# Combining the two expert rows of each token on POOL and DVE instead of on DVE alone, in a graph-transformer kernel

### Which function is being tuned?

```python
probs = jax.nn.softmax(xf @ gate_w + gate_b, axis=-1)
top2_vals, top2_idx = jax.lax.top_k(probs, 2)
cw = zeros((N, 8)).at[arange(N)[:, None], top2_idx].add(top2_vals)
# over the experts: acc + cw[:, e][:, None] * (gelu(xf @ W1[e] + b1[e]) @ W2[e] + b2[e])
x = x + ffn(layernorm(x))
xn = layernorm(x)
# layer 1, graph convolution
summed = segment_sum(xn[src], dst)
out = concatenate([xn, summed / maximum(deg, 1)]) @ weight
```

### Which lines change?

POOL multiplies the first row block by its weight in place and adds it to `z`, and DVE adds the second block as before once POOL has counted up `z_half`. SP issues both loads of a tile, and the ring holds eight tiles. A table store now stands 15 tiles behind the loads in SP's order, in place of 11. One count of a semaphore elsewhere (`chunk_landed`) follows from the reassigned semaphores.

```diff
@@ -118,7 +118,8 @@
 
 T_MOE = NT
 TURN_LAG = 8
-TABLE_LAG = 11
+TABLE_LAG = 15
+CG_RING = 8
 X_FROM = 8
 ACT_GO = 2 + MH
 T_L1 = T_MOE + NT
@@ -429,7 +430,7 @@
     be5 = [sb("be50", [BR, 2, D], R32, s78)]
     acc1 = sb("acc1", [TP, NT + 1, D], F32, s78)
     s7k = ExitStack()
-    cg = sb("cg", [P, 8, D], F32, s7k)
+    cg = sb("cg", [P, 2 * CG_RING, D], F32, s7k)
     s7k.close()
     x_rows = sb("x_rows", [P, UB, UG, 2 * D], R32, s78)
     idx1 = sb("idx1", [P, UC], I32, s78)
@@ -572,7 +573,7 @@
     def chunk_landed(k):
 
         b = k % (UB * UG)
-        return s[f"rw{b}"], (8 * NUN + 16 * len(range(b, NT, 4)) if b < 4 else past.get(f"rw{b}", 0)) + 16 * (k // (UB * UG) + 1)
+        return s[f"rw{b}"], (8 * NUN if b < 4 else past.get(f"rw{b}", 0)) + 16 * (k // (UB * UG) + 1)
 
     def chunk_used(k):
 
@@ -645,8 +646,8 @@
                             ("cg_ld0", "w1_ld", 48 + 4 * NCG), ("cg_ld1", "w2_ld", 64 + 4 * NCG), ("cg_ld2", "msg_ld1", 4 * NCG), ("cg_ld3", "xin_ld", 32 * NG),
                             ("rw5", "gat0", 16 * GC * NCG + 16 * NUN), ("rw6", "gat1", 16 * GC * NCG + 16 * NUN), ("ch_used", "bc_ps", NL * NG),
                             ("yo_st0", "rw0", 0), ("yo_st1", "rw1", 0), ("yo_st2", "rw2", 0), ("yo_st3", "rw3", 0),
-                            ("cg2_ld0", "rw0", 8 * NUN), ("cg2_ld1", "rw1", 8 * NUN), ("cg2_ld2", "rw2", 8 * NUN), ("cg2_ld3", "rw3", 8 * NUN),
-                            ("cg_used", "d_add", GT * NL * NG), ("tr_hi", "q_hi", 3 * NG * NL)):
+                            ("cg_ld4", "wq_ld", 160), ("cg_ld5", "bo_ld", 160), ("cg_ld6", "wvo_ld", 160), ("cg_ld7", "sm_ld", 352 + 32 * NL),
+                            ("cg_used", "d_add", GT * NL * NG), ("z_half", "h_rs", 2 * NG * NL), ("tr_hi", "q_hi", 3 * NG * NL)):
         s[new], past[new] = s[old], value
 
     block = ctx.enter_context(nc.Block())
@@ -724,7 +725,12 @@
 
     def cg_rows(t, k):
 
-        return cg[:, t % 4 * 2 + k, :]
+        return cg[:, t % CG_RING * 2 + k, :]
+
+    def cg_landed(t):
+
+        name = f"cg_ld{t % CG_RING}"
+        return s[name], past[name] + 32 * (t // CG_RING + 1)
 
     y_banks = [[pa[:, 0], pa[:, 1]], [pa[:, 2], pg[:, 0]]]
 
@@ -963,9 +969,10 @@
         p7(bs2[:, 1, :], a["L1_gnn_bias"].rearrange("(o n) -> o n", o=1).to_broadcast([TP, D]))
         def token_rows(t):
 
-            if t >= 4:
-                sp.wait_ge(s["cg_used"], past["cg_used"] + t - 3)
-            sp.dma_start(cg_rows(t, 0)[0:TP], ytok[t * TP:(t + 1) * TP, :]).then_inc(s[f"cg_ld{t % 4}"], 16)
+            if t >= CG_RING:
+                sp.wait_ge(s["cg_used"], past["cg_used"] + t - CG_RING + 1)
+            for k in range(2):
+                sp.dma_start(cg_rows(t, k)[0:TP], ytok[k * N + t * TP:k * N + (t + 1) * TP, :]).then_inc(cg_landed(t)[0], 16)
 
         for i in range(4):
             sp.wait_ge(s[f"yo_st{i}"], past[f"yo_st{i}"] + 16 * (NUN // 2))
@@ -1197,9 +1204,10 @@
         for i in range(4):
             pool.wait_ge(s[f"yo_st{i}"], past[f"yo_st{i}"] + 16 * (NUN // 2))
         for t in range(NT):
-            if t >= 4:
-                pool.wait_ge(s["cg_used"], past["cg_used"] + t - 3)
-            pool.dma_start(cg_rows(t, 1)[0:TP], ytok[N + t * TP:N + (t + 1) * TP, :]).then_inc(s[f"cg2_ld{t % 4}"], 16)
+            rows = cg_rows(t, 0)[0:TP]
+            pool.wait_ge(*cg_landed(t))
+            me.link(pool, nc.gpsimd.tensor_tensor(rows, rows, m12[:, 0, t:t + 1].to_broadcast([TP, D]), ALU.mult))
+            nc.gpsimd.tensor_tensor(z[:, t, :], z[:, t, :], rows, ALU.add).then_inc(s["z_half"], 1)
         with pool.If(rest_flag(pool) == 1):
             for j in range(GT):
                 pool.wait_ge(s[f"t1_st{j}"], 32 * NG)
@@ -3579,9 +3587,7 @@
             before = (g - 1) * GT
             for j in range(GT):
                 t = g * GT + j
-                dve.wait_ge(s[f"cg_ld{t % 4}"], past[f"cg_ld{t % 4}"] + 16 * (t // 4 + 1))
-                me.link(dve, nc.vector.scalar_tensor_tensor(zt(t), cg_rows(t, 0)[0:TP], m12[:, 0, t:t + 1], zt(t), ALU.mult, ALU.add))
-                dve.wait_ge(s[f"cg2_ld{t % 4}"], past[f"cg2_ld{t % 4}"] + 16 * (t // 4 + 1))
+                dve.wait_ge(s["z_half"], past["z_half"] + t + 1)
                 nc.vector.scalar_tensor_tensor(zt(t), cg_rows(t, 1)[0:TP], m12[:, 1, t:t + 1], zt(t), ALU.mult, ALU.add).then_inc(s["cg_used"], 1)
                 if g and j == 0:
                     row_scales(g - 1)
```

### What did one profiled run look like?

How to read it: one execution, slowest core, us unless ns; L and a number is a source line. 1 busy time by engine, 2 the same in 40 slices (tenths; PEclk the granted TensorE clock), 3 DMA queues, 4 the chain that set the end, 5 groups by cost and what they waited for, 6 DMA issues and landing times. The chain is left out here.

```text
span 2634.2 us, 47751 instructions
## 1 busy us (share of the span) xinstructions
PE 2351.9 (89%) x16285; PEld 2200.1 (84%) x16285; DVE 1827.9 (69%) x4659; ACT 1401.6 (53%) x3080; POOL 1273.5 (48%) x1451
## 2 busy tenths in 40 slices
PE   7788999899989999899789999957887999799988
PEld 6668999899979998899678989956776899699978
DVE  6566787687767777665776656556867677777665
ACT  4334556456555565455664344444344666566667
POOL 1203555254515543465787356633666566566610
PEclk9989999999999999999997799977989999999999
DMA  5111111111121112122443354545664466367621
GB/s 117 48 33 39 48 42 52 55 52 42 44 65 42 48 41 65 35 57 57 125 115 90 111 167 154 159 120 174 175 171 124 144 194 207 116 189 207 190 67 58
DMA packets 157181, 266.11 MB, mean 101 GB/s; under 512 B 40186, under 2 KB 101539, under 8 KB 156812
## 3 DMA queue, kind: packets, MB, share of 16 engines
q0 software_dynamic: 51504, 150.65, 20.8%
q1 hardware_dynamic: 105436, 112.38, 14.2%
HBM read 226.12 MB, written 36.83 MB: 100 GB/s over the span
## 5 line engine op out<-in xcount | busy, mean ns | idle before, releaser
L1048 POOL DMA_INDIRECT gat<-table,srcT x400 | 407.6, 1019 | 343.2 <-DVE m L3006 196.6
L1222 POOL DMA_INDIRECT x_rows<-table,srcT x392 | 405.1, 1034 | 249.6 <-issue 88.0
L681 PE MATMUL pa<-w,act 128*125 128x256 f32 x2400 | 359.7, 288 | 15.7 <-DVE act L2763 13.9
L681 PE MATMUL pb<-hT,w 128*128 128x378 f32 (+1 forms) x1920 | 337.8, 312 | 6.1 <-ACT gf L2139 4.9
L681 PEld LDWEIGHTS pa<-w,act 128*125 128x125 f32 x2400 | 314.9, 187 | 20.7 <-DVE act L2763 18.2
L681 PEld LDWEIGHTS pb<-hT,w 128*128 128x128 f32 x1920 | 287.9, 190 | 9.4 <-issue 3.5
L2763 DVE TENSOR_TENSOR act<-gf,act 128x378 fp32r<-128x378 f32 (+1 forms) x320 | 154.0, 483 | 107.2 <-ACT act L2142 64.2
L2139 ACT ACTIVATE gf<-pb,b1s 128x378 f32<-128x378 f32 (+1 forms) x320 | 165.6, 518 | 115.5 <-PE pb L681 99.4
L681 PE MATMUL pa<-fw,actb 128*125 128x256 f32 x1200 | 171.5, 284 | 12.9 <-DVE actb L3793 8.7
L2448 ACT ACTIVATE gf<-pb,bne 128x378 f32<-128x378 f32 (+1 forms) x215 | 130.1, 605 | 81.9 <-PE pb L681 37.9
L681 PEld LDWEIGHTS pa<-fw,actb 128*125 128x125 f32 x1200 | 152.5, 186 | 21.3 <-DVE actb L3793 16.0
(11 more groups left out here) (557 smaller groups left out, 5998.8 us busy)
## 6 DMA issues: line engine op xcount, KB each, us to landing
e<-in_L_ffn_W_dram SPq DMA_DIRECT2D x40, 512.0 KB, 5.3
spill<-m SPq DMA_DIRECT2D x80, 170.0 KB
msg<-spill SPq DMA_DIRECT2D x40, 340.0 KB
fraw<-in_L_ffn_W_dram SPq DMA_DIRECT2D x48, 256.0 KB
w1r<-in_L_mix_W_dram SPq DMA_DIRECT2D x7, 1024.0 KB, 4.9
gat<-table,srcT POOLq DMA_INDIRECT x400
x_rows<-table,srcT POOLq DMA_INDIRECT x392
fraw<-in_L_ffn_Wo_dram SPq DMA_DIRECT2D x24, 256.0 KB
```

The lines of the kernel that those rows point to most:

```text
L681: mm = nc.tensor.matmul(ps, lhs(l), rhs(r), start=first and n == 0, stop=last and n == 2)
L1048: pool.indirect_dma_start(out=gat[:, i % 2, c, :], out_offset=None, in_=table0, in_offset=bass.IndirectOffsetOnAxis(ap=srcT[:, i * GC + c: ...
L1222: pool.indirect_dma_start(out=x_rows[:, n % UB, c, :].bitcast(F32), out_offset=None, in_=table1, in_offset=bass.IndirectOffsetOnAxis(ap=sr ...
```

### How long did it take before?

| | us |
|---|---|
| median of three runs | 2636.8 |
| profiled execution | 2635.96 |
| its span | 2634.2 |
| DVE, first combine starts (L3583) | 1746.92 |
| last store into the table waited for in the chain of waits, from to | 1814.71, 1817.31 |
| PE busy, 1780 to 1790 | 6.58 |
| DVE busy, 1780 to 1790 | 9.21 |
| ACT busy, 1780 to 1790 | 5.54 |
| POOL busy, 1780 to 1790 | 2.60 |
| granted TensorE clock, 1780 to 1790, of 1 | 0.82 |
| granted TensorE clock, 1790 to 1801, of 1 | 0.54 |

### What did the forecast say?

DVE was taken to set the pace between the last scatter and the table's last store, with POOL then pacing the first group and PE a second limit. Gains of 0.7 + 4 x 1.8 = 7.9 us gave 2629 us, range 2620 to 2640.

### Faster or slower?

Slower: a run takes 0.52% more time than it did.

The changed kernel took 2649.74 us (median, 2641.09 to 2661.44), the kernel before 2636.74 beside it: a ratio of 1.0052 with a 95% interval of 1.0039 to 1.0065, so 13 us slower. The loss lies in the stretch of the change. From SP's first load of expert rows to POOL's first gather from the table, the kernel before took 74.55 us (1743.56 to 1818.11) and the changed one 87.99 (1743.06 to 1831.05), 13.4 more.

A forecast was written before the change was run, and what follows sets the result against it.

The forecast's parts named there:

- this stretch lies on the path to the end: Last scatter to the table's last store: layer 1's gathers wait for the whole table, so savings should reach the kernel's end.
- both blocks would lie there by 1747.2: Head of the stretch: with both loads on SP, both blocks there by 1747.2; before, DVE could go on only at 1749.95.
- 1.55 us a tile in the first group: First group: POOL takes over the pace with multiply 612 ns, add 725 ns and about 0.2 us between and behind them.
- 9.6 us a group: Other four groups: 11.45 us each on DVE, 9.1 without five adds; 9.6 allowed because PE becomes a second limit.
- 1756.2: First group: POOL delivers its fifth tile at 1755, statistics end near 1756.2 against 1756.88, 0.7 us gained.
- POOL's costs: POOL's work on each tile: a multiply of 612 ns and an add of 725 ns.
- What moving the adds is worth: Groups behind the first: a gain of about 1.8 us each, four times, from adds taken off DVE.
- the hindrance between POOL and DVE: In SBUF: POOL's 1.34 us a tile stops DVE throughout, 25 tiles lose 33 us, kernel about 2662 us; no separate chance.
- the 11.8 us that the move takes off DVE: Whole stretch: 25 adds of 470 ns leave DVE, 11.8 us; five of them fall in the first group.
- PE's need: PE over 25 tiles: 31.4 + 12.8 = 44.2 us, or 8.8 a group at the clock granted.
- A slower kernel: Whole kernel: slower by over 0.5% with a chance of 0.08; strongest way there, POOL and DVE hindering each other in SBUF.

### Why was the prediction wrong?

The main cause of the 13 us: the change put both loads of a tile on SP's queue as commands of 125 rows, and such commands kept the 16 DMA engines busy for only 34.0% of the time, at 119 GB/s. Two of them take 2.2 us and, with a tile's two stores between, 2.79 us, where the kernel before needed 11.45 us for a group of five tiles, or 2.3 a tile. With the same bytes and as many commands, cut to 112 and 13 rows, the engines were busy for 88.9% of the time, and the kernel ran at 0.9978 of the kernel before in place of 1.0052. With one command of 125 rows for both blocks, half the commands, it was 1.0051, so it is the number of rows that counts. A rule that fits is in the Trainium skill, "DMA: Bandwidth & Descriptors", section "Why a DMA increments its semaphore by 16 and not by 1": a transfer is split over the largest number of engines, at most 16, that divides the slowest dimension of both its sides, which for 125 rows is 5 and for 112 is 16. The trace comes near it: 5 of 16 is 31%, measured were 34.0 and 33.9%. It shows the share, not which engines worked, and the 3 points above 31 stay unexplained.

Point by point:

- That this stretch lies on the path to the end was right: it grew by 13.4 us, and the kernel by 13.0.
- The step that failed was that both blocks would lie there by 1747.2 and that POOL would then set the pace with 1.55 us a tile in the first group, DVE and PE with 9.6 us a group behind it. The first pair was only a little late (POOL began at 1747.55), but it was taken for granted that SP could deliver a pair as often as it could be used: the time that loads, and then loads and stores together, take on SP's queue was put at nothing. In place of 1.55 us the tiles came every 2.2 us, so the first group's statistics came at 1759.07, not near 1756.2. The four groups behind it took 14.2 us each on average ((1815.98 - 1759.07) / 4), not 9.6: 12.0 in the second, while SP only loaded, 18.1 in the third, where ACT waited for table stores that had to queue behind loads, 13.9 and 12.9 in the last two, with 2.79 us a tile. The latency of the first load was read from the trace, its rate was not. The kernel gave a hint that was passed over: it cuts its table stores to 112 and 13 rows.
- POOL's costs were right: 614 and 739 ns against 612 and 725.
- What moving the adds is worth was set too high. With the loads cut to 112 and 13 rows the groups behind the first took 10.8 us each with POOL's adds ((1800.49 - 1757.23) / 4), a gain of about 0.65 a group on the kernel before, where 1.8 was forecast. With the same loads and both adds on DVE they took 11.3, so the move itself gave 0.45. In the first group it lost: counted from the first load, its statistics came after 12.0 us with POOL's adds and after 10.6 with both on DVE. Each of these sizes comes from one trace. One reason shown is the hindrance between POOL and DVE that the prediction named as its worst case: DVE's add grew from 485 to 650 ns beside POOL, which gives back 4.1 of the 11.8 us that the move takes off DVE. The worst case had been put at 33 us.
- PE's need was read a little low: the 44.2 us hold 144 of the 150 matmuls. Until 1835, with all 150, it was 32.4 + 12.8 = 45.2 us, 9.0 a group in place of 8.8. That did not decide the result.
- A slower kernel was foreseen, with the wrong mechanism, POOL and DVE hindering each other. With both adds back on DVE and the 125-row loads on SP kept, the kernel was still at 1.0043.

Stores that wait behind loads in SP's order, and ACT's 17.0 us of waiting for them, look like a cause in the list of waits. With a ring of four tiles and the stores 11 tiles behind the loads that wait went away, and the time from the first load to layer 1's first gather fell only from 87.99 to 85.0 us, where the kernel before had 74.55.

### What carries over to other kernels?

Before a transfer moves to another queue, read the rate of that queue in the DMA view and not only the latency of one transfer: here a flat busy share of a third, with SP's issue times growing, was the sign that the form of the commands held the rate down. On SP's queue cut 125 rows to 112 and 13. And look for the instruction that waits for data at every tile: here POOL's idle time named the loads at once.

### What did the runs show of the hardware?

- Loads of 1 KB rows from SP's queue ran at 118 to 119 GB/s with 125 rows in a command and at 241 GB/s with 112 and 13, averaged over 16 us: twice the rate, at a busy share of 88.9% in place of 34.0%.
- SP's time at a load grew as loads piled up: the first six of the changed kernel took 0.26 to 0.56 us each, the next thirteen 0.87 to 1.20 (median of all 50: 0.92), as against 0.25 for SP's 25 in the kernel before, and with one command for both blocks 2.00 us. That a full queue holds SP back is the likely reading; no view shows the queue's length.
- POOL and DVE do hinder each other. In the kernel with 112 and 13 rows DVE's add, which reads two blocks of SBUF, took 466 to 977 ns, and POOL's add 722 to 917, while DVE's row statistics, with one input, stayed at 418 ns. The five adds of the last group, which began when POOL had finished, took 0.47 us each. The Trainium skill, "SBUF — State Buffer", section "SBUF: two separate sides", states that a DVE instruction with two SBUF inputs and a POOL instruction that reads SBUF exclude each other over a shared pair of ports; the trace agrees in which instructions grew.
